# Down weights held in SBUF for the last MoE units, their addresses in registers kept from the gate product, and address work placed between down products

## What was changed

The tanh tiles, `xscan` and `feat` become views of one arena of 32 KB in each partition. In stage 8, when the scan is over, the down weights of all 16 experts are loaded over it in 16 transfers, high halves of all experts first and then low halves, so that one expert lies `KC * D` elements behind the one before in each half, the same stride as in the gate and up weights. Units that start in stage 9 or 10 (now the ones called late, before those from stage 8 on: 32 routed ones where there were 44) read their down weights there, through the registers that their gate product used, which are therefore kept up to the down product; no down load is issued for them. The two shared experts of these stages have their down weights loaded into `w_lin` and `w_scan`. From stage 8 on the register work for the next unit is issued between the matmuls of the down product of an older one, and not between its two halves. The twelve routed units of stage 8 have their low half computed by GpSimd and their rows kept by VectorE and stored by SyncE, as those before them; late rows are held in the old `down` buffers. Gathered rows go to `w_kv`, `texts`, `work` and `xn` (a ring of two buffers for group 1, of four for groups 2 and 3) where a ring of six lay in the tanh tiles, `xscan` and `feat`. The assignment of units to slots comes out the same.

```diff
+RESIDENT = 5
...
-        if v.routed:
-            v.entries = (entries, entries + 1)
-        elif v.f:
-            v.entries = (entries,)
+        v.late = v.routed and v.at >= LATE
+        if v.at < LATE:
+            if v.routed:
+                v.entries = (entries, entries + 1)
+            elif v.f:
+                v.entries = (entries,)
         entries += len(v.entries)
         v.bank = len(freed)
-        v.late = v.routed and v.at >= LATE
...
-LATE = STEPS * SLOTS
+LATE = (STEPS + 1) * SLOTS
...
+        arena = sb("arena", [P, E * 2 * KC * D // 2])
+        ring = HRING * 4 * TOK
+        tanh_tiles = arena[:, 0:ring].rearrange("p (r j t) -> p r j t", r=HRING, j=4)
+        xscan = arena[:, ring:ring + NT * D].rearrange("p (t d) -> p t d", t=NT)
+        feat = arena[:, ring + NT * D:ring + NT * D + KC * TOK].rearrange("p (c t) -> p c t", c=KC)
+        resident = arena[:, :].bitcast(F16).rearrange("p (h e k d) -> p h e k d", e=E, h=2, k=KC)
...
-        rows_ring = [tanh_tiles[:, n // 2, 2 * (n % 2):2 * (n % 2) + 2].rearrange("p a (k d) -> p (a k) d", k=2) for n in range(2 * (HRING - 1))]
-        rows_ring += [xscan[:, :, :], feat[:, :, :].rearrange("p c (k d) -> p (c k) d", k=2)]
-
-        y_late = [tanh_tiles[:, HRING - 1, n] for n in range(4)]
+        rows_ring = [w_kv[:, :, :, :].rearrange("p a k d -> p (a k d)").bitcast(F32).rearrange("p (k d) -> p k d", k=NT),
+                     texts[:, 0:NT * D].rearrange("p (k d) -> p k d", k=NT)]
+        rows_ring += [work[:, 1024 * n:1024 * (n + 1)].rearrange("p (k d) -> p k d", k=NT) for n in range(3)] + [xn[:, :, :]]
+
+        y_late = [down[:, n].rearrange("p a b c -> p (a b c)").bitcast(F32) for n in range(4)]
+        down_last = [w_lin, w_scan]
...
+                if v and not v.routed and v.f and v.at >= LATE:
+                    sp.wait_ge(wo_ps, 2 * STEPS)
+                    sp.dma_start(down_last[v.e - E][:, :, :, :].rearrange("p h k d -> p (h k d)"), down_dram[v.e]).then_inc(last_loaded, 16)
+                if s == STEPS and i >= RESIDENT and (i - RESIDENT) % 3 == 0 and (i - RESIDENT) // 3 < E:
+                    e = (i - RESIDENT) // 3
+                    if e == 0:
+                        sp.wait_ge(rho_part, STEPS * SETS)
+                    sp.dma_start(resident[:, :, e].rearrange("p h k d -> p h (k d)"), down_dram[e].rearrange("p (h n) -> p h n", h=2)).then_inc(resident_loaded, 16)
...
-            def product(out_, terms):
+            def product(out_, terms, step=None):
 
                 for n, (lh, ll, rh, rl) in enumerate(terms):
                     pe.matmul(out_, lh, rh, start=n == 0, stop=False)
+                    if step:
+                        step(3 * n)
                     pe.matmul(out_, lh, rl, start=False, stop=False)
+                    if step:
+                        step(3 * n + 1)
                     last = pe.matmul(out_, ll, rh, start=False, stop=n == len(terms) - 1)
+                    if step:
+                        step(3 * n + 2)
                 return last
 
...
-            def addresses(v):
+            def word(v):
 
                 if v.pair == 0:
                     pe.wait_ge(ids_ready, v.g + 1)
-                word = pe.value_load(ids[0:1, v.g % 2, v.pair:v.pair + 1])
-                owners[v.n] = [pe.snap((word >> (4 * b)) & 15, min_val=0, max_val=E - 1) for b in range(2)]
-                for e in owners[v.n]:
-                    for c in range(2 * KC):
-                        pe.lower_val((e * (KC * D) + c * P) * 2)
+                words[v.n] = pe.value_load(ids[0:1, v.g % 3, v.pair:v.pair + 1])
+
+            def owner(v, b):
+
+                e = pe.snap((words[v.n] >> (4 * b)) & 15, min_val=0, max_val=E - 1)
+                owners.setdefault(v.n, []).append(e)
+                if b == 1:
+                    words.pop(v.n)
+
+            def offsets(v, b, cs):
+
+                for c in cs:
+                    pe.lower_val((owners[v.n][b] * (KC * D) + c * P) * 2)
+
+            def addresses(v):
+
+                word(v)
+                for b in range(2):
+                    owner(v, b)
+                for b in range(2):
+                    offsets(v, b, range(2 * KC))
+
+            def address_step(v, m):
+
+                if m == 0:
+                    word(v)
+                if m == 2:
+                    owner(v, 0)
+                if m in (3, 4):
+                    offsets(v, 0, (2 * (m - 3), 2 * (m - 3) + 1))
+                if m == 6:
+                    owner(v, 1)
+                if m in (7, 8):
+                    offsets(v, 1, (2 * (m - 7), 2 * (m - 7) + 1))
+
+            def woven(T):
+
+                ahead, done = began(T, -1), began(T, DOWN)
+                return ahead if ahead and ahead.routed and done and done.routed and T >= STEPS * SLOTS else None
 
             def gate(v):
...
-                owners.pop(v.n, None)
-
-            def down_part(v, b):
+                if not v.late:
+                    owners.pop(v.n, None)
+
+            def down_part(v, b, ahead):
+
+                step = (lambda m: address_step(ahead, 6 * b + m)) if ahead else None
 
                 if b == 0:
                     low_wait(pe, v.n)
@@ -979,30 +1076,41 @@
                         pe.wait_ge(y_kept, count)
                     else:
                         pe.wait_ge(y_used, count)
-                n = v.entries[b if v.routed else 0]
-                pe.wait_ge(down_loaded[n % 4], 16 * (n // 4 + 1))
+                if v.late:
+                    pe.wait_ge(resident_loaded, 16 * E)
+                    e = owners[v.n][b]
+                    w = [[resident[:, h, bass.ds(e, 1), f].rearrange("p o d -> p (o d)") for f in range(2)] for h in range(2)]
+                elif v.entries:
+                    n = v.entries[b if v.routed else 0]
+                    pe.wait_ge(down_loaded[n % 4], 16 * (n // 4 + 1))
+                    w = [[down[:, n % 4, h, f] for f in range(2)] for h in range(2)]
+                else:
+                    pe.wait_ge(last_loaded, 32)
+                    w = [[down_last[v.e - E][:, h, f] for f in range(2)] for h in range(2)]
                 if v.routed:
                     cut = [slice((2 * b + f) * P, (2 * b + f + 1) * P) for f in range(2)]
                     last = product(psY[:, bank % 2, b * D:(b + 1) * D], [(hid_hi[:, v.n % 4, cut[f]], hid_lo[:, v.n % 4, cut[f]],
-                                                                         down[:, n % 4, 0, f], down[:, n % 4, 1, f])
-                                                                        for f in range(2)])
+                                                                         w[0][f], w[1][f]) for f in range(2)], step)
                 else:
                     for t in (2 * b, 2 * b + 1):
                         cut = slice(t * P, (t + 1) * P)
                         last = product(psY[:, bank % 2, t % 2 * D:t % 2 * D + D],
                                        [(hid_hi[:, (v.n - 1 + f) % 4, cut], hid_lo[:, (v.n - 1 + f) % 4, cut],
...
-                        down_part(v, b)
+                        down_part(v, b, woven(T - b))
...
-                if v and v.routed:
+                if v and v.routed and not woven(T):
                     addresses(v)
```

More of the change, by code:

```diff
@@ L77, in batch @@
         return self.t // HALVES
-GROUPS = STEPS // 2
+TILES = [(0, 1), (2, 3), (4, 5), (6, 7)]
+GROUPS = len(TILES)
+PLACED = {ts[-1] + 2: g for g, ts in enumerate(TILES)}
 CHUNKS = 2 * NT
[L82 to L85, removed]
+BLOCKS_OF = [len(ts) * TOK * TOPK // P + E for ts in TILES]
+PAIRS_OF = [n // 2 for n in BLOCKS_OF]
+FIRST_R = [sum(PAIRS_OF[:g]) for g in range(GROUPS)]
+REGION = [0, 1, 0, 1]
+BLOCKS = max(BLOCKS_OF)
+REGION_ROWS = [P * max(n for n, at in zip(BLOCKS_OF, REGION) if at == r) for r in range(max(REGION) + 1)]
+PIECE = 512
+FILL_AT = (1, 2)
+WORDS = BLOCKS // 2
+IN_XSCAN = len(TILES[0]) * NT
+IN_WORK = 16
+ROWS_RING = 6
+KEPT = STEPS - 2
 PLACE = 4
@@ L100, with chunks, columns, last_unit @@
 ADD_LAG = 9
-ROWS_RING = 6
-PIECES = 12
 COMB_AT = [(6 * SLOTS, 5), (8 * SLOTS, 5), (10 * SLOTS, 5)]
+def chunks(g):
+    return [t * NT + j for t in TILES[g] for j in range(NT)]
+def columns(g):
+    return (0, CHUNKS) if len(TILES[g]) == 2 else (TILES[g][0] % 2 * NT, (TILES[g][0] % 2 + 1) * NT)
+def last_unit(g):
+    return OF_R[FIRST_R[g] + PAIRS_OF[g] - 1]
 @dataclass
@@ L143, in plan @@
         for u in range(18 if s > STEPS else 16):
-            if 6 <= u < 10 and s < LAST:
+            if 6 <= u < 10 and s - 2 < STEPS:
                 continue
[L146 to L149, removed]
+            left = [g for g in range(GROUPS) if nxt[g] < PAIRS_OF[g] and (s, u) >= (TILES[g][-1] + 2, 12)]
+            if left:
+                routed(s, u, left[0])
     units.sort(key=lambda v: v.at)
@@ L274, in build @@
         down_dram = nc.dram_tensor("down_split", [EX, P, 2 * KC * D], F16, kind="Internal").ap()
```

(91 more changed lines are left out.)

141 lines of the change are left out of this document (64 added, 77 removed).

## What the kernel has to compute

```python
def _L1_ffn_ref(hidden_states, router_w, bias, gate_w, up_w, down_w, sh_gate_w, sh_up_w, sh_down_w):
    ...
    x = hidden_states.reshape(-1, D)
    topk_idx, tw = _route(x, router_w, bias)
    combine = (jax.nn.one_hot(topk_idx, E, dtype=tw.dtype) * tw[..., None]).sum(1)
    h = jnp.einsum('td,edf->etf', x, gate_w)
    u = jnp.einsum('td,edf->etf', x, up_w)
    y = jnp.einsum('etf,efd->etd', jax.nn.silu(h) * u, down_w)
    routed = jnp.einsum('etd,te->td', y, combine)
    sh = jax.nn.silu(x @ sh_gate_w) * (x @ sh_up_w) @ sh_down_w
    return (routed + sh).reshape(hidden_states.shape)
```

## Where the time went without the edit

| | before |
|---|---|
| time, median of 3 (lowest to highest) | 1540.37 us (1539.18 to 1544.11) |
| the profiled execution | 1541.63 us, its span 1539.9 us |
| TensorE busy | 1279.4 us, 83% of the span |
| ScalarE, VectorE, GpSimd busy | 1080.5, 952.2, 530.0 us |
| granted TensorE clock, mean | 0.934 |
| chain that ended last | TensorE 47%, ScalarE 20%, VectorE 20%, issue 6%, GpSimd 4%, DMA 2% |
| down loads `down<-down_split` | 208 of 256 KB, 2.9 us to landing |
| DMA moved | 207.59 MB, 135 GB/s |

### Profiler output for the unedited kernel

One profiled execution on the slowest core, in us unless ns is written; L12 is line 12 of the kernel. 1 busy time (PEld: TensorE's weight loads), 2 busy tenths in 40 slices (PEclk: granted clock), 3 DMA queues, 4 the chain that ended last, 5 costly groups with the idle time before them and its releaser, 6 DMA issues.

```text
span 1539.9 us, 34591 instructions
## 1 busy us (share of the span) xinstructions
PE 1279.4 (83%) x11876; PEld 756.9 (49%) x11876; DVE 952.2 (62%) x2301; ACT 1080.5 (70%) x1781; POOL 530.0 (34%) x505
## 2 busy tenths in 40 slices
PE   5777776788588989998999899989997997889960
PEld 2212242334134655665465546555566576667750
DVE  7997648644853576468646775697448877323423
ACT  4998887786796989888988998887893342323320
POOL 1101022122273321324642545246435343704316
PEclk8868998988889999999999999999999998989995
DMA  7763702313131443355543564444447545779953
GB/s 210 227 198 95 164 1 69 108 35 88 35 109 42 118 126 106 70 147 161 169 95 110 159 179 112 123 113 145 108 120 203 166 116 147 207 180 257 291 162 119
DMA packets 234434, 207.59 MB, mean 135 GB/s; under 512 B 121946, under 2 KB 191138, under 8 KB 234274
## 3 DMA queue, kind: packets, MB, share of 16 engines
q1 hardware_dynamic: 210017, 160.29, 39.3%
q0 software_dynamic: 12288, 33.57, 6.9%
q10 hardware_dynamic: 11968, 11.54, 2.2%
HBM read 110.01 MB, written 70.16 MB: 117 GB/s over the span
## 4 chain that ended last, share of the span: by engine, by line
PE 47%; ACT 20%; DVE 20%; issue 6%; POOL 4%; DMA 2%; SPq 0%; POOLq 0%; DVEq 0%; ACTq 0%
ACT tanh_tiles L1251 17%; PE psF L1020 8%; PE psE L866 6%; PE psE L868 5%; PE psE L867 5%; PE psY L866 3%; PE psY L868 3%; PE psY L867 3%; PE psF L866 2%; PE psF L872 2%; PE psF L867 2%; POOL work L852 2%; PE psF L868 2%; PE psF L1190 1%; DVE xc L1601 1%
## 5 line engine op out<-in xcount | busy, mean ns | idle before, releaser
L1251 ACT ACTIVATE tanh_tiles<-feat,text_bias 128x512 f32<-128x512 f32 x1232 | 774.5, 713 | 65.1 <-DVE feat L1627 57.5
L1020 PE MATMUL psF<-tanh_tiles,wslide 128*32 128x512 f32 x2464 | 365.7, 654 | 60.1 <-ACT tanh_tiles L1251 59.5
L1270 ACT CAST hid<-tile 128x512 f16<-128x512 f32 x128 | 78.6, 614 | 131.4 <-DVE tile L1656 129.5
L1656 DVE TENSOR_TENSOR tile<-tile,psE 128x512 f32<-128x512 f32 x128 | 87.5, 684 | 132.4 <-PE psE L868 77.3
L799 POOL TENSOR_TENSOR hid<-tile,hid 128x512 f16<-128x512 f32 x76 | 88.5, 1166 | 229.1 <-ACT hid L1270 228.6
L866 PE MATMUL psY<-down,hid 128*128 128x256 f16 x512 | 142.0, 277 | 26.6 <-issue 12.0
L823 POOL DMA_INDIRECT xs_rows<-xs,slot_i x128 | 126.3, 987 | 99.3 <-issue 35.6
L852 POOL TENSOR_TENSOR work<-work 128x512 f16<-128x512 f32 (+1 forms) x80 | 95.6, 1198 | 156.2 <-DVE work L1797 156.2
L866 PE MATMUL psE<-xg,up_hi 128*128 128x128 f16 x768 | 147.3, 220 | 1.3 <-ACT tile L1278 1.2
L866 PE MATMUL psE<-xg,gate_hi 128*128 128x128 f16 x768 | 142.2, 221 | 6.5 <-issue 5.6
L1020 PEld LDWEIGHTS psF<-tanh_tiles,wslide 128*32 128x32 f32 x2464 | 53.4, 112 | 191.1 <-ACT tanh_tiles L1251 145.2
(11 more groups left out here) (311 smaller groups left out, 2871.2 us busy)
## 6 DMA issues: line engine op xcount, KB each, us to landing
down<-down_split SPq DMA_DIRECT2D x208, 256.0 KB, 2.9
y_rows<-hid SPq DMA_DIRECT2D x52, 256.0 KB, 2.6
xs_rows<-peakT SPq DMA_DIRECT2D x24, 512.0 KB, 6.5
y_rows<-tanh_tiles ACTq DMA_DIRECT2D x44, 256.0 KB
down_split<-hid SPq DMA_DIRECT2D x18, 256.0 KB, 3.3
xscan<-in_x SPq DMA_DIRECT2D x8, 512.0 KB, 5.6
x<-in_x SPq DMA_DIRECT2D x8, 512.0 KB, 5.5
w_lin<-w_split SPq DMA_DIRECT2D x15, 256.0 KB, 3.0
```

Source lines behind the costliest of these rows:

```text
L1020: last = pe.matmul(psF[32 * j:32 * j + 32, RHO, :], wslide[:, c, 31 - g:63 - g], tanh_tiles[:, st.at(SETS, 2 * g + c) % HRING, j], start=g ...
L1251: act.activation(tanh_tiles[:, n % HRING, j], feat[:, c], ACT.Tanh, bias=text_bias[:, c, col:col + 1]).then_inc(h_ready, 1)
L1270: act.copy(hid_hi[:, n], tile[:, v.n % 2]).then_inc(ghi_done, 1)
L1656: dve.tensor_tensor(tile[:, n], tile[:, n], psE[:, (2 * v.n + 1) % 3], ALU.mult).then_inc(g_done, 1)
```

## Forecast, written ahead of the run

From 1190 us on it took the kernel as bound in turn by the last tile's chain, group 3's scatter, TensorE and the final gathers. Sum: 1540.4 - 5 - 5 + 1, about 1531 us, range 1521 to 1543.

## Measured

Run time went up by 2.8%.

The changed kernel took 1582.23 us (median, 1575.66 to 1584.49) against 1537.41 us before: 1.0276 times as long, interval 1.0257 to 1.0296, so about 45 us slower. The prediction was 1531 us, range 1521 to 1543.

A forecast was written before the change was run, and what follows sets the result against it.

The forecast's parts named there:

- these register addresses: Late down products: down matmuls now carry register addresses too; a reason to count only half of the up to 10 us.
- Removing the wait for down loads: Group 3's scatter: shared down product about 2.6 us, earlier restart about 1 us, short waits 1.5 us; 5 us gained.
- with resident weights TensorE does that down product in the gap: At the 8.4 us wait behind the scatter: a shared down product, 24 matmuls, about 2.6 us, moves into the wait.
- Issuing the register work for the next unit between down matmuls: Down products: register work woven between matmuls hides gaps of 11.2 us, up to 10 us for group 3; counted 5 us.
- I count half: Woven register work: of up to 10 us that can hide for group 3, 5 us were counted as gain.
- the prediction's own objection: TensorE's sequencer also paces gate and up products, which profit from its lead in the down product; so half counted.
- The way to the other side: Register-addressed down matmuls cost 0.3 us on 32 late units, GpSimd delays last tile 3 us: about 1548 us; slower 0.12.
- Less DMA traffic: Last TensorE stretch: DMA engines saturated yet hardly waited for; no term in the sum.
- Stage 8 was to lose 1 us: Stage 8: more GpSimd work, low halves of twelve units, and a ring of two for its gathers: plus 1 us.
- The final gathers were unchanged: The last 50 us are gathers, which the change doesn't shorten.

## Looking back

### Why the prediction was wrong

The main cause: reading the resident down weights through registers costs 22.6 us (1578.6 us with it and 1556.0 us with constant addresses, both with the register work for the next unit in its old place). TensorE's instruction issue sets the pace of the last 24 MoE units: their distance rose from 5.38 to 6.50 us, and with constant addresses and the old place of the register work it was 5.39 us. The prediction named these register addresses, but its sum gave them no cost of their own; they only halved what the moved register work was to give. The 22.6 us are half of the 45 us that the change cost. Most of the other half, 14.4 us, came from a semaphore shared by two loads and from the extra GpSimd work of stage 8: with constant addresses, the old place of the register work, a semaphore for each load and the low halves back on VectorE the kernel took 1541.5 us, 1.0013 times as long as before. TensorE's busy share and clock show none of the slower pace: over the last 24 units it was busy for 91% of the time at full clock both before and after. Below, units are counted from 1 to 52, the last being the last MoE unit; 1 to 18 are stage 8 and the start of stage 9.

- **Removing the wait for down loads was to give 5 us; the stretch from unit 18 to 29, which holds that wait, lost 8.** The step that failed is "with resident weights TensorE does that down product in the gap". The product that waits there is one of a shared expert, and its weights aren't among the resident ones. The change loads them into `w_lin` and `w_scan`, by the same SyncE queue, the second behind the same transpose that waits for the scatter, and both products wait for both loads. So the first shared product, whose own load was issued at 1315.9 us, now waits for the second's, issued at 1353.4 us: 14.6 us where the wait had been 8.4. With a semaphore for each (and low halves on VectorE) the first shared product ran at 1336.8 us, the wait was 7.2 us and units 26 to 29 took 25.4 us, before 27.0. Faster late units alone don't help there: with constant addresses and the old place of the register work, but the one semaphore, TensorE only came to the same load earlier and waited 18.5 us for it. All of it stood in the diff.
- **Issuing the register work for the next unit between down matmuls was to give 5 us; it cost about 0.2 us a unit.** The step that failed is "I count half" of the up to 10 us that could hide. With constant addresses it did hide a part: 7.0 us of gaps were left of 11.0 over 23 units. But the prediction's own objection, that the gate product profits from the lead that the sequencer gains in the down product, was worth more: 184 gate matmuls covered 39.0 us where they had covered 33.4, and a unit took 5.59 us instead of 5.39. Over register addresses it was 6.50 instead of 6.32 us. The order of the instructions fits this: in the old place six matmuls at constant addresses stand between the register work and the gate product, and in the new one three do. A run that moves only this distance wasn't made. The load of the word is the longest piece of the register work. Behind the first down matmul it cost 0.69 us in the timeline of the changed kernel (0.80 us between two starts, where queued matmuls are 0.11 us apart), and about 0.57 us in the kernel before, behind the sixth (0.68 us between two starts), each time with other register work beside it. The Trainium skill, "DMA: Bandwidth & Descriptors", section "Latency and other measured facts", gives `tensor_load` a floor of about 600 ns; the two gaps are of that size, but no run here times the load by itself.
- **The way to the other side named the cause and gave it a third of its size.** It said that the sequencer could bound the unit and put 0.3 us on each late unit; with the register work in its old place it was 6.32 - 5.39 = 0.93 us. Two things were missed. The down product wasn't only to carry register addresses, it got eight register instructions in each unit, four because the low halves lie at another offset than those kept. When four of the eight were taken away, a unit became 0.36 us shorter. And the cost doesn't stay in the down product: of the 0.93 us, 0.48 are in it and 0.36 in the gate product behind it, which the change never touched (184 gate matmuls cover 39.0 us behind eight register instructions, 36.0 behind four and 33.4 behind none). That the up product ran slower than the equal gate product (39.8 us against 33.4) was in the trace of before; it was a sign that issue was already near the limit. The Trainium skill, "Perfetto Trace Analysis", section "Sequencer Loop", has the sequencer push engine instructions into a queue and carry out control instructions itself; by that rule, register work delays whatever comes behind it as soon as the queue runs dry, and the trace agrees: with the register work in one block, the idle gap between the halves of a down product was 0.93 us with the eight added instructions, where it was 0.41 us before.
- **Less DMA traffic was counted for nothing, rightly.** From unit 29 to 52 the DMA queues moved 30.06 MB before, 18.10 MB after, and 18.07 MB with constant addresses and the old place of the register work, as these lines show in this order. In the last of the three the pace was 5.39 us, that of before: here, less traffic on DMA engines that nobody waits for gave nothing back.

```profile
DMA packets 38801, 30.06 MB, mean 242 GB/s; under 512 B 24032, under 2 KB 31871, under 8 KB 38783
```

```profile
DMA packets 32288, 18.10 MB, mean 121 GB/s; under 512 B 23311, under 2 KB 31247, under 8 KB 32271
```

```profile
DMA packets 32268, 18.07 MB, mean 146 GB/s; under 512 B 23302, under 2 KB 31228, under 8 KB 32252
```

- **Stage 8 was to lose 1 us and lost 8.** The term was mis-sized, and in part its mechanism held. With the low halves back on VectorE (and the semaphores apart) units 1 to 18 took 139.1 us instead of 142.3; before it took 134.4. In the kernel with constant addresses and the old place of the register work, ScalarE waited 7.5 us of this stretch (1168 to 1302 us) for the low halves on GpSimd, and GpSimd's gathers, which stand in front of them, waited 7.1 us for VectorE to free their buffers:

```profile
ACT tile L1387 <- POOL hid L851: 7.5, 2, 4.1
...
POOL w_kv L828 <- DVE xc L1709: 7.1, 2, 3.9
```

  The other 4.6 us stay open.
- **The final gathers were unchanged, as said:** from the last unit to the end 53.2 us after, 54.7 us before.

### What to carry to other kernels

Where TensorE runs short matmuls with addresses from registers, count the register instructions of each product in the compiled program. Two products of equal shape at different paces, while nobody waits for data, suggest that issue is the limit, and then a fetched weight at a constant address can be cheaper than a resident one that has to be looked up. Register work is best followed by a run of matmuls at constant addresses before the next product that needs registers: here the gate product was fast with six such matmuls ahead of it and slow with three, although the gaps of the down product had become shorter. So judge such a move by the distance of the units and not by the idle time that it closes. And before a wait is counted as removed, see whose wait it is, and whether what replaces it stands in the same queue or counts on the same semaphore.

### What the runs showed of the hardware

- A register instruction of TensorE costs about 0.09 us where issue is the limit (0.36 us for four in each unit, about half of it in the gate product behind), and folding three steps of arithmetic into one instruction costs no more than one addition (pace 6.30 and 6.32 us).
- The cost of register work in one product appears in the next one: 184 gate matmuls cover 33.4 us behind a down product at constant addresses with the register work in its middle. They need 39.0 us when that work is spread over the down product, the same 39.0 us when the down matmuls have eight register instructions of their own instead, and 39.9 us with both.
- Spreading the register work between the down matmuls shortened the gaps (11.0 to 7.0 us in 23 units) and still made the unit longer, by 0.20 us where addresses were constant (pace 5.59 and 5.39 us) and by 0.18 us where they were not (6.50 and 6.32 us).
